# Cross-attentions with heads of 8 worked by head pairs instead of groups of four heads

## The chip, the cores and the metric

The kernel runs on the 8 cores of one Trainium2 chip. Every core takes one of the 8 batches and all weights; nothing is exchanged between cores. The time is that of the device in microseconds, on the slowest of the 8 cores, and the number quoted for a kernel is the median of its runs. TensorE (PE, with its weight loads apart as PEld), VectorE (DVE), ScalarE (ACT), GpSimd (POOL) and SyncE (SP) each run their own queue of instructions in order, and meet at semaphores.

## The reference, cut to what matters

The network has four layers, each an attention and a feed-forward part. The change touches two of the attentions: the cross-attention of layer 0 and the attention of layer 3. Both compute the same thing, with 16 heads of 8 elements, 256 query tokens and 1601 context tokens (64 wide) in each batch:

```python
q = x @ Wq                      # 256 x 128: 16 heads of 8
k, v = ctx @ Wk, ctx @ Wv       # 1601 x 128 each
attn = softmax(q @ k.T * 8 ** -0.5)   # per head, over 1601 keys
y = attn @ v                    # 256 x 128
```

The softmax is computed with the row's true maximum over all 1601 keys subtracted.

## The kernel before, in words

`split_cross` (L1321) is one such attention. Keys and queries are held in bf16 pieces whose sum carries the fp32 value. A head takes 64 partitions (8 rows for each of its 8 elements: 6 for the products of pieces, 2 spare), so a tile `kt` or `qs` of 128 partitions holds two heads, `j` = 0 in the lower half and `j` = 1 in the upper, and its middle index `g` (0 to 7) runs over head pairs.

The work goes by groups `n` of four heads, which are the pairs 2n and 2n+1. For each group:

- **Maxima** ("max", L1457 on PE, L1546 on DVE). Scores with the queries on the partitions: for each head, 2 query tiles by 4 chunks of 401 keys, which makes 32 items of 401 columns for a group. They go through a ring of PSUM banks 4 and 5 (two items, one DVE instruction of 802 elements) and bank 6 (one item, 401 elements), in turn. DVE reduces each to a column of `mx`. All items of group 0 but the last go two at a time.
- **place, cut, neg**: DVE reduces `mx` to the negated maxima (L1551), POOL cuts them into two bf16 pieces (L1585, L1587), PE turns these into rows (L1432, 8 matmuls), and ACT copies them into the two spare rows of `qs` (L1506, two copies of 2x512). With them there, a score comes out of the product with its maximum subtracted.
- **Scores** (L1445): keys on the partitions, 13 key tiles of 128 (the last has 65). One step `u` is one key tile by four heads, 4 matmuls of 256 columns into two PSUM banks; banks 0 to 3 hold two steps. ACT takes the exponentials of both banks by one instruction of 1024 elements (L1514).
- **Weigh** (L1473): 4 fp32 matmuls of the values (9 columns of `v` for a head: 8 and a one, which gives the sum) into four column groups of bank 7, accumulated over the 13 tiles. The page counts two records for each.
- **take, turn**: ACT copies bank 7 out (L1521), PE transposes it (L1481), and DVE divides by the sums (L1564, L1569).

`split_plan` (L1246) sets the order in which every engine's queue is written: key steps in slots, and the 32 maxima of group n+1 spread by the constants `LENGTH` over the 13 steps of group n, beginning 5 key tiles earlier (`LEAD`). So PE's queue alternates between scores, maxima and weigh. The maxima of group 0 come before the first scores, with DVE as their consumer. The first call (`ready`, layer 0, wq is None) has its queries in place and projects the values (L1422, five steps "vproj") between the maxima of group 0. The second call (layer 3) projects its own queries, cuts them, sends the pieces by DMA (L1395), and PE waits for these DMAs ahead of the first maxima.

`wide_cross` (L1652), the second attention of layer 1 with heads of 32, is not changed. It works by head pairs already: scores go through the three banks 0 to 2, one bank for each head, two key tiles at a time; maxima through the bank pairs 3, 4 and 5, 6; its exponentials are ACT instructions of 512 elements (L1842) and its reduces of 802 (L1856), negated maxima L1870, L1914, L1916, L1732, L1833.

## Time and profile before

| | |
|---|---|
| median of 3 runs | 664.45 us (664.27 to 666.01) |
| the profiled execution, its own time | 664.86 us |
| its span on core 1, the slowest (all cores 653.9 to 663.1 us) | 663.1 us |
| busy in the span: PE, DVE, ACT, POOL | 523.1 (79%), 336.3 (51%), 274.0 (41%), 89.9 (14%) us |
| first attention of this kind on core 1 | about 70.5 to 168 us |
| second one | about 536 to 636 us |
| HBM over the whole span | 15 GB/s |

The span is the time from the first to the last instruction on the slowest core, and 1.8 us of the execution lie around it. A record of a matmul begins when it starts streaming, and its end is modelled, so that starts of neighbouring records tell how fast PE takes them. A record of DVE or ACT overlaps the next one a little, so a run of instructions gives their distance better than one duration does. The shares of busy time are averages over some thirty stages; the two attentions have to be read by themselves.

### The profile page before, as it was taken

The page shows a single profiled execution, that of the slowest core. Times are in us where ns is not written, and L with a number is a line of the kernel's source. Part 1 is how long each engine was busy: PE and PEld are TensorE (multiplying, and loading weights), DVE is VectorE, ACT ScalarE, POOL GpSimd, SP SyncE. Part 2 cuts the span into 40 slices and gives each one's busy share as a digit, 9 for nine tenths or more (in the row PEclk, how much of TensorE's full clock was granted, in tenths as well). Part 3 has the DMA queues.
Part 4 walks back from the last instruction along what each step waited for, and adds up shares of the span by engine and source line. Part 5 has one row for each costly group of instructions (what it writes and reads, how often), then busy time and mean ns, then how long its engine had stood idle before and what let it go on. Part 6 is the DMA issues. An engine that isn't in the chain of part 4 may idle for free. (4 is left out here: it accounts for less than half of the span.)

```text
span 663.1 us, 11578 instructions; the slowest of 8 cores (653.9 to 663.1 us)
## 1 busy us (share of the span) xinstructions
PE 523.1 (79%) x4690; PEld 260.3 (39%) x4690; DVE 336.3 (51%) x634; ACT 274.0 (41%) x453; POOL 89.9 (14%) x173
## 2 busy tenths in 40 slices
PE   4299678988689779999899999776871656988854
PEld 2266322322256553454454555452441322232222
DVE  2344779970443553544444542243817247888144
ACT  3133036879022245544544434421231212577931
POOL 2420000000323450000000000114103020000012
PEclk9999659989785989999999989996585675799975
DMA  5390000000260000000000000006015400000000
GB/s 113 33 203 17 2 0 1 2 1 2 64 179 18 21 6 0 2 1 2 1 1 2 1 2 1 1 5 119 1 52 124 87 25 0 1 2 2 1 1 8
DMA packets 22162, 18.33 MB, mean 28 GB/s; under 512 B 7886, under 2 KB 18286, under 8 KB 22110
## 3 DMA queue, kind: packets, MB, share of 16 engines
q1 hardware_dynamic: 22014, 17.40, 12.6%
q8 instruction: 37, 0.61, 0.4%
q0 software_dynamic: 96, 0.20, 0.1%
q14 instruction: 15, 0.12, 0.1%
HBM read 10.12 MB, written 0.13 MB: 15 GB/s over the span
## 5 line engine op out<-in xcount | busy, mean ns | idle before, releaser
L1546 DVE TENSOR_REDUCE mx<-ps 128x2 f32<-128x802 f32 (+1 forms) x158 | 124.0, 829 | 27.6 <-PE ps L1457 26.7
L1514 ACT ACTIVATE probs<-ps 128x1024 f32<-128x1024 f32 (+1 forms) x104 | 101.5, 1041 | 23.7 <-PE ps L1445 23.4
L1856 DVE TENSOR_REDUCE mx<-ps 128x2 f32<-128x802 f32 x64 | 62.3, 991 | 78.6 <-PE ps L1707 78.6
L1842 ACT ACTIVATE probs<-ps 128x512 f32<-128x512 f32 (+1 forms) x112 | 57.3, 563 | 68.8 <-PE ps L1776 68.8
L1457 PE MATMUL ps<-kt,qs 64*128 64x401 bf16 x256 | 61.8, 402 | 20.4 <-DVE mx L1546 17.0
L1473 PE MATMUL ps<-probs,v 128*9 128x256 f32 (+1 forms) x832 | 67.6, 396 | 0.4 <-ACT probs L1514 0.4
L1755 PE MATMUL ps<-qf,kf 32*128 32x256 f32 (+1 forms) x416 | 60.3, 404 | 9.1 <-ACT probs L1842 6.2
L1707 PE MATMUL ps<-kf,qf 32*128 32x401 f32 x256 | 57.3, 542 | 0.0
L1445 PE MATMUL ps<-qs,kt 64*128 64x256 bf16 (+1 forms) x416 | 47.2, 286 | 11.3 <-ACT qs L1506 7.9
L1755 PEld LDWEIGHTS ps<-qf,kf 32*128 32x128 f32 (+1 forms) x416 | 34.9, 182 | 36.3 <-ACT probs L1842 23.1
L1457 PEld LDWEIGHTS ps<-kt,qs 64*128 64x128 bf16 x256 | 15.3, 97 | 74.3 <-DVE mx L1546 58.9
L111 PE MATMUL ps<-steady,identb 128*128 128x512 bf16 x92 | 28.5, 448 | 10.3 <-PEq L2361 4.6
L1792 PE MATMUL ps<-probs,v 128*32 128x256 f32 (+1 forms) x416 | 36.1, 396 | 0.0
L1798 PE MATMUL ps<-probs,ones_f 128*32 128x256 f32 (+1 forms) x416 | 34.8, 384 | 0.0
L1445 PEld LDWEIGHTS ps<-qs,kt 64*128 64x128 bf16 (+1 forms) x416 | 18.9, 99 | 34.3 <-ACT probs L1514 18.5
L814 ACT ACTIVATE probs<-ps 128x768 f32<-128x768 f32 (+1 forms) x16 | 14.6, 917 | 28.6 <-PE ps L731 16.8
L153 POOL TENSOR_TENSOR rstd<-var_eps,mhalf 128x1 f32<-128x1 f32 x26 | 14.4, 555 | 83.9 <-DVE var_eps L147 83.5
L1585 POOL CAST max_pieces<-negm 128x8 bf16<-128x8 f32 x8 | 1.5, 194 | 167.2 <-DVE negm L1551 167.2
L1707 PEld LDWEIGHTS ps<-kf,qf 32*128 32x128 f32 x256 | 20.6, 185 | 5.7 <-issue 3.6
L1473 PEld LDWEIGHTS ps<-probs,v 128*9 128x9 f32 (+1 forms) x832 | 12.9, 89 | 24.0 <-issue 17.9
L1500 ACT ACTIVATE v<-ps 128x432 f32<-128x432 f32 (+1 forms) x10 | 4.8, 482 | 40.9 <-PE ps L1422 40.9
L853 DVE RECIPROCAL rden<-ps 128x256 f32<-128x256 f32 x8 | 14.1, 1757 | 14.9 <-PE ps L774 14.9
(377 smaller groups left out, 768.5 us busy)
## 6 DMA issues: line engine op xcount, KB each, us to landing
kt<-k SPq DMA_DIRECT2D x12, 400.2 KB, 8.2
kt<-ones_rows SPq DMA_DIRECT2D x4, 400.2 KB, 5.2
li<-in_L_xattn_a_li_w SPq DMA_DIRECT2D x5, 256.0 KB, 4.0
ctx_s<-in_ctx_t SPq DMA_DIRECT2D x2, 400.2 KB, 5.1
qs<-q_pieces SPq DMA_DIRECT2D x9, 64.0 KB, 9.4
wq<-in_l_wq SPq DMA_DIRECT2D x2, 256.0 KB, 4.1
wk<-in_l_wk SPq DMA_DIRECT2D x2, 256.0 KB, 4.2
wv<-in_l_wv SPq DMA_DIRECT2D x2, 256.0 KB, 4.8
```

What stands on the lines that cost most here:

```text
L111: pe.matmul(k.ps[:, bank, :], k.identb[:], k.steady[:], start=True, stop=True)
L1445: ins = pe.matmul(pair[0:m, j, S * i:S * i + S], kt[half, g, P * t:P * t + m], qs[half, g, :], start=True, stop=True)
L1457: ins = pe.matmul(bank(step, i)[:, 0:CH], qs[half, g, tok:tok + P], kt[half, g, lo:lo + CH], start=True, stop=True)
L1473: ins = pe.matmul(obank[32 * jj:32 * jj + 9, :], v[0:m, t, 9 * h:9 * h + 9], pr[0:m, u % 3, at:at + S], start=(t == 0), stop=(t == KT - 1))
L1514: act.activation(pr[0:m, u % 3, :], pair[0:m].rearrange("p a n -> p (a n)"), ACT.Exp, scale=scale).then_inc(s_free, 1)
L1546: dve.tensor_reduce(mx[:, n % 2, i0:i0 + count], src, AX_X, ALU.max).then_inc(freed(step), 1)
L1707: return pe.matmul(two(of)[:, i, 0:CH], qf[r, n, tok:tok + P], kf[r, n, lo:lo + CH], start=True, stop=True)
L1755: pe.matmul(o[i][0:m, S * at:S * at + S], kf[rows(p, i), n, P * t:P * t + m], qf[rows(p, i), n, :], start=(at == 0), stop=False)
L1792: ins = pe.matmul(obank[c:c + 32, :], v[0:m, t, 32 * h:32 * h + 32], pr[0:m, ring, i, S * at:S * at + S], start=(T == 0), stop=False)
L1798: ins = pe.matmul(lbank[c:c + 32, :], ones_f[0:m, :], pr[0:m, ring, i, S * at:S * at + S], start=False, stop=(2 * T + at >= KT - 2))
L1842: act.activation(pr[0:m, s % RINGS, i, 0:wide], bank(of)[0:m, 0:wide], ACT.Exp, scale=scale).then_inc(bank_free, 1)
L1856: dve.tensor_reduce(mx[:, p % 2, i, :], two(of)[:, :, 0:CH], AX_X, ALU.max).then_inc(pair_free, 1)
```

## The change

`split_plan` is replaced by `narrow_plan`, which follows the plan of `wide_cross`. The unit is now a pair `p` of heads, of which there are 8. The 1601 keys of a pair's scores are worked in `KSTEPS` = 7 steps `T` of two key tiles (the last step has the single tile of 65 rows). A step has one bank for each of the two heads, out of three (banks 0 to 2), and ACT takes 512 elements from each. The maxima of a pair are 7 items: 6 of two heads by 512 keys (one query tile each, 1024 elements for DVE) and one with the last 65 keys of both query tiles. The items of pair p+1 stand behind the scores of steps 0 (two of them) to 5 of pair p. Only pair 0's maxima stand ahead of all scores. Weigh puts two heads by two key tiles into the four column groups, and the turn is a product with `pick`, which adds the two key tiles' sums. Place, cut, neg, take and turn happen for each pair: 8 times instead of 4 in each attention. The work of products is the same: 1601 keys by 256 queries by 16 heads, twice.

```diff
-NG = B * GT
-LEAD = 5
-LENGTH = dict(scores=0.25, weigh=0.6, qproj=0.9, kproj=0.9, vproj=1.0, neg=0.25)
...
+KSTEPS = (KT + 1) // 2
+PAIRS = H // 2
+RINGS = 4
+WCH = 4 * CH
...
+def narrow_plan(ready):
+    values = [("bank", "vproj", s) for s in range(5)]
+    plan = [] if ready else [("bank", "qproj"), ("qsplit",), ("qsend",)] + values
+    for T in range(KSTEPS):
+        plan.append(("pair", "max", 0, T))
+        if ready and T < 5:
+            plan.append(values[T])
+    plan += [("cut", 0), ("bank", "neg", 0)]
+    for p in range(PAIRS):
+        for T in range(KSTEPS):
+            maxes = [] if p + 1 == PAIRS else [("max", p + 1, i) for i in ((0, 1), (2,), (3,), (4,), (5,), (6,), ())[T]]
+            plan.append(("scores", p, T, tuple(maxes)))
+            if T == KSTEPS - 2 and p + 1 < PAIRS:
+                plan.append(("cut", p + 1))
+            if T:
+                plan.append(("weigh", p, T - 1))
+            elif p:
+                plan += [("weigh", p - 1, KSTEPS - 1), ("take", p - 1)]
+            if T == 3 and p:
+                plan.append(("pair", "turn", p - 1))
+        if p + 1 < PAIRS:
+            plan.append(("bank", "neg", p + 1))
+    plan += [("weigh", PAIRS - 1, KSTEPS - 1), ("take", PAIRS - 1), ("pair", "turn", PAIRS - 1)]
...
+        def bank(of):
+            return k.ps[:, banks[of] % 3, :]
+        def two(of):
+            return k.ps[:, 3 + 2 * (pairs[of] % 2):5 + 2 * (pairs[of] % 2), :]
+        def wait_bank_reuse(pe, of):
+            if banks[of] >= 3:
+                pe.wait_ge(bank_free, banks[of] - 2)
+        def wait_pair_reuse(pe, of):
+            if pairs[of] >= 2:
+                pe.wait_ge(pair_free, pairs[of] - 1)
...
+            def max_products(of):
+                g, T = of[1], of[2]
+                wait_pair_reuse(pe, of)
+                for i in range(2):
+                    if T < 6:
+                        tok, lo = P * (T // 3), BANK * (T % 3)
+                        ins = pe.matmul(two(of)[:, i, :], qs[half(i), g, tok:tok + P], kt[half(i), g, lo:lo + BANK], start=True,
+                                        stop=True)
+                    else:
+                        for qt in range(QT):
+                            ins = pe.matmul(two(of)[:, i, P * qt:P * qt + last_rows], qs[half(i), g, P * qt:P * qt + P],
+                                            kt[half(i), g, 3 * BANK:LC], start=True, stop=True)
+                ins.then_inc(pair_full, 1)
...
+                            for qt in range(QT):
+                                ins = pe.matmul(bank(of)[CC * i:CC * i + 2, P * qt:P * qt + P], pc[:, p % 2, qt, i, :],
+                                                k.identb[:], start=True, stop=True)
+                    ins.then_inc(bank_full, 1)
...
+                elif kind == "scores":
+                    p, T, items = step[1:]
+                    wait_bank_reuse(pe, ("scores", p, T, 1))
+                    if T == 0:
+                        wait_bank_free(pe, ("neg", p))
+                    for at, t in enumerate(tiles_of(T)):
+                        m = rows_in(t)
+                        for i in range(2):
+                            ins = pe.matmul(bank(("scores", p, T, i))[0:m, S * at:S * at + S], kt[half(i), p, P * t:P * t + m],
+                                            qs[half(i), p, :], start=True, stop=True)
+                            if t == tiles_of(T)[-1]:
+                                ins.then_inc(bank_full, 1)
+                    for of in items:
+                        max_products(of)
...
+                    p, T = step[1], step[2]
+                    ring = column(p, T) % RINGS
+                    if p == 0 and T == 0:
+                        wait_bank_free(pe, ("vproj", 4))
+                        pe.wait_ge(o_clear, 1)
+                    if T == 0 and p:
+                        pe.wait_ge(taken, p)
+                    wait_bank_free(pe, ("scores", p, T, 1))
+                    for at, t in enumerate(tiles_of(T)):
+                        m = rows_in(t)
+                        for i in range(2):
+                            c, h = 32 * (2 * i + at), 2 * p + i
+                            ins = pe.matmul(obank[c:c + 9, :], v[0:m, t, 9 * h:9 * h + 9], pr[0:m, ring, i, S * at:S * at + S],
+                                            start=(T == 0), stop=(2 * T + at >= KT - 2))
...
+                elif kind == "pair":
+                    p, of = step[2], step[1:]
+                    if p == 0:
+                        pe.wait_ge(picked, 1)
+                    pe.wait_ge(taken, p + 1)
+                    wait_pair_reuse(pe, of)
+                    for qt in range(QT):
+                        ins = pe.matmul(two(of)[:, 0, 18 * qt:18 * qt + 18], oc[:, p % 2, P * qt:P * qt + P],
+                                        pick[:].rearrange("p i e -> p (i e)"), start=True, stop=True)
+                    ins.then_inc(pair_full, 1)
...
+                elif kind == "scores":
+                    p, T = step[1], step[2]
+                    s, m, wide = column(p, T), rows_in(2 * T), S * len(tiles_of(T))
+                    if s >= RINGS:
+                        act.wait_ge(pv_done, s - RINGS + 1)
+                    for i in range(2):
+                        of = ("scores", p, T, i)
+                        wait_bank_full(act, of)
+                        act.activation(pr[0:m, s % RINGS, i, 0:wide], bank(of)[0:m, 0:wide], ACT.Exp,
+                                       scale=scale).then_inc(bank_free, 1)
...
+                    p = step[1]
+                    act.wait_ge(pv_done, KSTEPS * (p + 1))
+                    if p >= 2:
+                        act.wait_ge(pair_full, pairs["turn", p - 2] + 1)
+                    act.activation(oc[:, p % 2, :], obank, ACT.Copy).then_inc(taken, 1)
...
+            def reduce(of):
+                h, T = of[1] % 2, of[2]
+                dve.wait_ge(pair_full, pairs[of] + 1)
+                if T < 6:
+                    dve.tensor_reduce(mx[:, h, 4 * (T // 3) + T % 3, :], two(of), AX_X, ALU.max).then_inc(pair_free, 1)
+                else:
+                    dve.tensor_reduce(mx[:, h, 3:8:4, :].rearrange("p q i -> p i q"),
+                                      two(of)[:, :, 0:QT * P].rearrange("p i (q n) -> p i q n", n=P)[:, :, :, 0:last_rows],
+                                      AX_X, ALU.max).then_inc(pair_free, 1)
+            dve.memset(obank, 0.0).then_inc(o_clear, 1)
...
+                elif kind == "cut":
+                    p = step[1]
+                    dve.wait_ge(pair_free, pairs["max", p, KSTEPS - 1] + 1)
+                    if p >= 2:
+                        dve.wait_ge(cut, 2 * p - 2)
+                    dve.tensor_reduce(negm[:, p % 2, :, :], mx[:, p % 2, :, :].rearrange("p (q c) j -> p q j c", c=4), AX_X,
+                                      ALU.max, negate=True).then_inc(placed, 1)
...
+                    yb = two(of)[:, 0, 0:18 * QT].rearrange("p (q i e) -> p q i e", q=QT, i=2)
...
+                    dve.tensor_tensor(y[:, :, 16 * p:16 * p + 16].rearrange("p q (i e) -> p q i e", e=8), yb[:, :, :, 0:8],
+                                      rden[:].rearrange("p q (i e) -> p q i e", e=1).broadcast_to([P, QT, 2, 8]),
+                                      ALU.mult).then_inc(pair_free, 1)
...
+            cols = k.ident[:].rearrange("p (i a e) -> p i a e", i=2, a=2)
+            pool.tensor_tensor(pick[:], cols[:, :, 0, 0:9], cols[:, :, 1, 0:9], ALU.add).then_inc(picked, 1)
```

PE's queue in the first attention, about the place where the second unit's negated maxima go in (`identb,max_pieces` is neg, `qs,kt` into 256 columns is scores, `kt,qs` is maxima, `probs,v` is weigh). Before, group 1:

```order
L1445 MATMUL ps<-qs,kt_30 65x256 x4
L1457 MATMUL ps<-kt_30,qs 128x401 x2
L1473 MATMUL ps<-probs,v 9x256 x4
L1457 MATMUL ps<-kt_30,qs 128x401
L1432 MATMUL ps<-identb,max_pieces 2x128 x8
L1473 MATMUL ps<-probs,v 9x256 x4
L1457 MATMUL ps<-kt_30,qs 128x401 x2
L1445 MATMUL ps<-qs,kt_30 128x256 x4
```

With the change, pair 1:

```order
L1371 MATMUL ps<-kt_30,qs 128x65 x4
L1429 MATMUL ps<-probs,v 9x256 x4
L1410 MATMUL ps<-qs,kt_30 65x256 x2
L1429 MATMUL ps<-probs,v 9x256 x4
L1394 MATMUL ps<-identb,max_pieces 2x128 x4
L1410 MATMUL ps<-qs,kt_30 128x256 x4
L1367 MATMUL ps<-kt_30,qs 128x512 x4
L1429 MATMUL ps<-probs,v 9x256 x2
L1410 MATMUL ps<-qs,kt_30 128x256 x4
L1367 MATMUL ps<-kt_30,qs 128x512 x2
L1429 MATMUL ps<-probs,v 9x256 x4
```

Between neg and the next scores there stood a weigh step and two maxima; now nothing does, and the first maxima of the next pair stand behind those scores.

DVE's queue from the start of the attention to the first negated maxima. Before:

```order
L1546 TENSOR_REDUCE mx<-ps 128x2 x16
L1551 TENSOR_REDUCE negm<-mx 128x8
L1556 MEMSET ps 128x256
L1546 TENSOR_REDUCE mx<-ps 128x2
L1546 TENSOR_REDUCE mx<-ps 128x1
```

With the change, and on to the third pair's:

```order
L1486 TENSOR_REDUCE mx<-ps 128x2 x6
L1488 TENSOR_REDUCE mx<-ps 128x2x2
L1514 TENSOR_REDUCE negm<-mx 128x4
L1486 TENSOR_REDUCE mx<-ps 128x2 x6
L1488 TENSOR_REDUCE mx<-ps 128x2x2
L1514 TENSOR_REDUCE negm<-mx 128x4
L1486 TENSOR_REDUCE mx<-ps 128x2 x5
L1522 RECIPROCAL rden<-ps 128x4
L1524 TENSOR_TENSOR y_15<-ps,rden 128x2x16
L1486 TENSOR_REDUCE mx<-ps 128x2
L1488 TENSOR_REDUCE mx<-ps 128x2x2
L1514 TENSOR_REDUCE negm<-mx 128x4
```

Sixteen reduces ahead of the first negated maxima have become seven, and from the third pair on a turn stands between the fifth and the sixth.

## Rows read from the trace of the kernel before

**Rows 1.** Stages of the two attentions, by busy time; columns as headed:

```profile
core 1: us, PE busy (x) PEld busy (x) DVE busy (x) ACT busy (x) POOL busy (x), PEclk, DMA share, GB/s
70.00:93.60 23.60, 15.60 (x71) 6.92 (x72) 17.68 (x22) 3.59 (x7) 0.40 (x2) 0.54 0.00 1
93.60:152.50 58.90, 52.44 (x581) 16.73 (x582) 46.20 (x69) 42.81 (x47) 1.20 (x6) 0.92 0.01 1
```

**Rows 2.** Timeline, start of the first attention: start us, us, engine, line, operation:

```profile
70.53 1.63 PEld L1422 LDWEIGHTS ps<-wcv,ctx_s 65*128 65x128 f32 x12 [1.02 <-issue]
...
72.99 5.49 DVE L1546 TENSOR_REDUCE mx<-ps 128x2 f32<-128x802 f32 x6 [2.75 <-PE ps L1457]
...
93.61 0.80 PE L1445 MATMUL ps<-qs,kt 64*128 64x256 bf16 x5 [1.39 <-ACT qs L1506]
```

**Rows 3.** Timeline, the second attention: first maxima, table load, first scores, last take:

```profile
541.81 0.52 PE L1457 MATMUL ps<-kt,qs 64*128 64x401 bf16 x4 [2.36 <-DMA qs<-q_pieces]
...
561.60 1.28 ACT L1514 ACT_TABLE_LOAD   x1
561.73 0.80 PE L1445 MATMUL ps<-qs,kt 64*128 64x256 bf16 x5 [1.39 <-ACT qs L1506]
...
634.22 0.39 ACT L1521 ACTIVATE ot<-ps 128x256 f32<-128x256 f32 x1 [0.80 <-PE ps L1473]
```

**Rows 4.** Timeline, the takes of groups 1, 2 and 3 in the first attention:

```profile
135.21 0.38 ACT L1521 ACTIVATE ot<-ps 128x256 f32<-128x256 f32 x1 [1.37 <-PE ps L1473]
153.56 0.39 ACT L1521 ACTIVATE ot<-ps 128x256 f32<-128x256 f32 x1 [1.22 <-PE ps L1473]
166.57 0.39 ACT L1521 ACTIVATE ot<-ps 128x256 f32<-128x256 f32 x1 [0.80 <-PE ps L1473]
```

**Rows 5.** Timeline, scores and their exponentials in group 0, a dense stretch of group 1:

```profile
105.28 0.38 PE L1445 MATMUL ps<-qs,kt 64*128 64x256 bf16 x4
...
105.77 1.02 ACT L1514 ACTIVATE probs<-ps 128x1024 f32<-128x1024 f32 x1 [1.02 <-PE ps L1445]
...
118.01 0.39 PE L1445 MATMUL ps<-qs,kt 64*128 64x256 bf16 x4 [0.48 <-ACT probs L1514]
118.24 0.33 PE L1457 MATMUL ps<-kt,qs 64*128 64x401 bf16 x2
118.50 0.62 PE L1473 MATMUL ps<-probs,v 128*9 128x256 f32 x8
118.68 1.48 DVE L1546 TENSOR_REDUCE mx<-ps 128x2 f32<-128x802 f32 x2 [0.28 <-PE ps L1457]
...
119.05 0.34 PE L1457 MATMUL ps<-kt,qs 64*128 64x401 bf16 x1
```

**Rows 6.** Timeline, group 3, which has no maxima beside it:

```profile
153.84 11.94 ACT L1514 ACTIVATE probs<-ps 128x1024 f32<-128x1024 f32 x13
```

**Rows 7.** Timeline, a pair's end in the unchanged `wide_cross`:

```profile
301.86 1.08 ACT L1842 ACTIVATE probs<-ps 128x512 f32<-128x512 f32 x2 [1.20 <-PE ps L1776]
...
302.45 0.17 DVE L1870 TENSOR_REDUCE negm<-mx 128x4 f32<-128x16 f32 x1
...
302.96 0.22 POOL L1916 TENSOR_TENSOR max_pieces<-negm,max_pieces 128x4 bf16<-128x4 f32 x1
...
304.40 0.29 PE L1732 MATMUL ps<-identb,max_pieces 128*128 128x128 bf16 x2
...
304.72 0.38 ACT L1833 ACTIVATE neg_rows<-ps 128x256 bf16<-128x256 f32 x1 [0.52 <-PE ps L1732]
```

**Rows 8.** Stages around a fall of the granted clock, columns as in rows 1:

```profile
133.00:134.00 1.00, 0.32 (x6) 0.10 (x5) 0.63 (x2) 0.83 (x2) 0.00 (x0) 1.00 0.00 0
...
137.00:138.00 1.00, 1.00 (x12) 0.13 (x8) 0.52 (x1) 1.00 (x2) 0.00 (x0) 0.50 0.00 0
```

**Rows 9.** Timeline of core 2, the takes of its groups 1 and 2:

```profile
132.26 0.38 ACT L1521 ACTIVATE ot<-ps 128x256 f32<-128x256 f32 x1 [1.37 <-PE ps L1473]
149.14 0.39 ACT L1521 ACTIVATE ot<-ps 128x256 f32<-128x256 f32 x1 [1.22 <-PE ps L1473]
```

More of the change, by code:

```diff
@@ L1604, in rows_in @@
     return min(P, LC - P * t)
+def narrow_plan(ready):
[21 more added lines that the diff above has]
+    plan += [("weigh", PAIRS - 1, KSTEPS - 1), ("take", PAIRS - 1), ("pair", "turn", PAIRS - 1)]
+    banks, pairs = {}, {}
+    for step in plan:
+        if step[0] == "bank":
+            banks[step[1:]] = len(banks)
+        elif step[0] == "pair":
+            pairs[step[1:]] = len(pairs)
+        elif step[0] == "scores":
+            for i in range(2):
+                banks["scores", step[1], step[2], i] = len(banks)
+            for of in step[3]:
+                pairs[of] = len(pairs)
+    return plan, banks, pairs
```

430 lines of the change are left out of this document (127 added, 303 removed).

## The prediction

> **What bounds the kernel now.** I began with the busy time by stage, since the page's shares are means over the whole network. Before the first scores of an attention of this kind, DVE is busy for 17.68 of 23.60 us and the granted clock is 0.54, nearly the lower of its levels, 1.2 GHz [rows 1]. This is the start: DVE takes its reduces back to back, and PE waits. In the next 58.90 us, three groups, PE is busy 52.44 and DVE 46.20 us, at a clock of 0.92 [rows 1]. So a head pair (half a group) costs 58.90 / 6 = 9.8 us there, no engine is far from full, and PE is the nearest. The last group has no maxima beside it: its exponentials run 13 in 11.94 us, 0.91 us apart, and ACT sets the pace [rows 6]. From the first scores to the last take the attention needs 166.57 - 93.61 = 73.0 us, the second one 634.22 - 561.73 = 72.5 us [rows 2 to 4]. I look for the change in these three parts: the start, the middle, the last unit.
>
> **Prices.** Six reduces of 802 elements take 5.49 us and one lasts 0.98: they are 0.90 apart [rows 2]. One of 802 and one of 401 take 1.48, so the 401 last 0.58 and an element costs (0.98 - 0.58) / 401 = 1.0 ns [rows 2, 5]. The trace has no reduce of 1024: by that slope it lasts 1.21 us at a distance of 1.13 (bounds: 0.90, and twice the 401's, 1.16). The small one of 260 lasts 0.43. On PE a scores step holds the queue 0.23 us, a maxima pair 0.26 (0.30 with 512 columns), a weigh step 0.55; from maxima to reduce pass 0.44 (0.49 with 512), from scores to exponential 0.49 [rows 5]. A pair of exponentials of 512 takes 1.08 us [rows 7], the two 0.49 apart against 0.91 for one of 1024 [rows 6]. Negated maxima: from DVE's place to the end of POOL's cut 302.45 to 303.18, 0.73 us; from neg to ACT 0.32 for two matmuls (0.37 for four); a copy 0.38 [rows 7].
>
> **The start gets shorter.** Sixteen reduces become six of 1024 and one of 260. In the second attention PE's first maxima stay where the DMAs put them, 541.81 [rows 3]. Reduces: 541.81 + 0.49 + 6 x 1.13 + 0.43 = 549.5; cut 550.3; neg at the low clock 0.6, two copies 0.76, 0.1 to the scores: 551.7 instead of 561.73, **-10.0 us**. The two value projections that move ahead of the DMA wait cost nothing: PE stands idle there for 2.36 us [rows 3], and they need some 1.3; without that cover they would cost those 1.3. In the first attention the maxima now open the block at 70.5, where the value projections began [rows 2]. These (12 weight loads for two of them in 1.63 us [rows 2]) now stand between all maxima. At the full clock DVE still paces: scores at 80.6. At the low one a projection and a maxima pair need some 2.2 us, scores at 83.9. The clock was low there [rows 1], with PE less busy than it will be, so I take 83.0 instead of 93.61: **-10.5 us** (bounds -9.7 and -13.0).
>
> **The middle gets longer.** This is the step that decides. Pair p+1's maxima stand behind the first scores of pair p, and these wait for pair p's negated maxima. So DVE's work on a pair and the way back through POOL, PE and ACT follow one another once for each pair, and nothing of the next pair can be reduced meanwhile. From a pair's first scores: maxima at 0.23, first reduce 0.72, the fifth at 0.72 + 4 x 1.13 = 5.24, the turn's two small operations 6.37 to 6.77 (0.40, two of the 0.17 kind [rows 7] with a wait between them). The sixth item's bank pair comes free with the fifth reduce at 6.45, its reduce starts at 7.0; the last one starts at 8.13 and ends at 8.56; place and cut till 9.33. On PE the weigh step ahead of neg waits for the sixth exponential pair and ends at 9.4. Neg 9.4, ACT 9.77, two copies 10.53, next scores 10.65: with a semaphore's delay **10.7 us a pair**. Low bound 10.3, if neither the sixth item nor the weigh step is late; high bound 11.2, if one more weigh step (0.55 [rows 5]) lies in the way. Before, neg was covered by a weigh step and two maxima, and DVE went on to the next group's items meanwhile.
>
> What lies beside this: ACT has 12 x 0.49 + 2 x 0.28 + 0.76 + 0.39 = 7.6 us a pair, 0.9 more than before, and would cost 7 us an attention only if ACT became the bound. PE's 56 weigh steps instead of 52 lie in its waits.
>
> The first pair has no turn (10.1 at the full clock). The low clock adds to it: in the second attention an estimate of 2.6 with the table load of 1.28 [rows 3], in the first 1.1. The last pair: six steps of one exponential, PE's answer and 0.49, some 1.14 each, with take, two last exponentials and weigh 9.1 us. **First attention**: 11.2 + 6 x 10.7 + 9.1 = 84.5 against 73.0, **+11.5**. **Second**: 12.7 + 64.2 + 9.1 = 86.0 against 72.5, **+13.5**.
>
> **Sum**: -10.5 - 10.0 + 11.5 + 13.5 = +4.5 us. The profiled execution took 664.86, so 669.4; the median of the runs is 0.4 lower, and I predict **669.0**.
>
> **A rule weighed.** DVE's instructions for maxima fall from 79 to 56 an attention at equal elements. A group's 32 items are 10.7 reduces of 802 and as many of 401, some 0.90 and 0.50 apart: 14.9 us. Two pairs are 2 x (6 x 1.13 + 0.33) = 14.2 us. That 0.7 us a group is DVE time which the chain above doesn't give back. The Trainium skill ("Perfetto Trace Analysis", "Optimizing Scalar/DVE Operations") says that fewer, larger operations raise the throughput of a saturated engine. By that rule the middle should shorten; the trace agrees on the price of an instruction, but DVE is busy for only 46.20 of 58.90 us [rows 1].
>
> **Rivals.** A measurement of this kernel tells a change of about 0.3%, 2 us, from none.
>
> *The chain at its floor, faster.* With 10.3 a pair and the first attention's start at the full clock: first -13.0 + (10.1 + 61.8 + 9.1 - 73.0) = -5.0, second -10.0 + (12.4 + 61.8 + 9.1 - 72.5) = +0.8; together -4, **660.5**. It decides from the pair's price: below 10.3 us the starts win, as 4.5 / 12 = 0.37. For it: denser PE at the start. Against: every number in the chain is a smooth one, and none allows for a late semaphore.
>
> *The clock falls at the pairs' ends, slower still.* In the stretch ahead of the fall, PE was busy 0.32 us of one (133 to 134), and the clock then stood at 0.50 [rows 8]; that group took 153.56 - 135.21 = 18.35 us [rows 4], on core 2 without it 149.14 - 132.26 = 16.88 [rows 9]. So a fall costs 1.5 us. The change has an idle stretch of about 1 us from neg to scores, 14 times instead of 6. Falls at half of them: 7 x 1.5 = 10 us, **679**; at all, 690. Against: most ends before, of much the same kind, caused none. The Trainium skill ("TensorE: Matmul & The Clock Gate", "A second HAM failure mode: psum-queue depth-cycling") has a kernel whose short pauses between groups of matmuls make the clock go up and down; by that rule this rival is the likely one, and the trace bears it out at one end.
>
> *DVE runs through, much faster.* Where the larger reduces alone set the pace, as by the first rule, a pair costs 6 x 1.13 + 0.33 + 0.17 + 0.40 = 7.7 us, the main part 7 x 7.7 + 9.1 = 63.0, and the sum is -10.0 - 9.5 - 20.5 = -40, **625**. The order of PE's queue speaks against it.
>
> *Gains and costs cancel*: within 2 us of 664.45. The change then does what it says, and only the sum is nothing.
>
> **Chances.** My forecast (666.5 to 673) 0.45; falling clock 0.19; cancelled 0.13; floor 0.21; DVE through 0.02. Slower 0.64, same 0.13, faster 0.23. The pair's price alone, 10.3 to 11.2, moves the sum by -5 to +6; down to the floor with its better start it is 659, up to half the ends with a fall it is 680, and that range leaves out some 2 in 10.
>
> **What would show it.** Seven reduces, and first scores near 83 and 552 us; pairs 10.7 us apart by ACT's takes; at each pair's end DVE idle for about 2.8 us and PE for about 1 us between neg and scores, ended by ACT's copies; the last take some 9 us after the last pair's first scores; granted clock near 1.0 in the middle. Wrong: takes under 10.3 us apart, reduces that run on during neg, or a clock under 0.9 in the middle.

## The result, and the profile after

| | before | after |
|---|---|---|
| time of the slowest core, us (median, lowest to highest) | 665.22 (664.27 to 666.01), 4 runs | 673.62 (670.72 to 675.65), 4 runs |
| span, mean of the 8 cores, us | 658.0 in the profiled execution; 657.0 to 661.8, mean 659.4, in 22 more | 667.0 in the profiled one; 664.5 to 667.5, mean 666.1, in all four |

The ratio is 1.0124 with a 95% interval of 1.0075 to 1.0172, that is +8.3 us (+5.0 to +11.4): slower, where +4.5 had been forecast. The profiled execution took 675.65 us. In some executions of these kernels one die runs at a lower clock: the ratios, intervals and mean spans leave these out, while a time in us is the median of all executions.

**The start** got shorter as forecast. Timeline of the kernel after, core 1, second attention:

```profile
541.73 0.61 PE L1367 MATMUL ps<-kt,qs 64*128 64x512 bf16 x4 [1.59 <-DMA qs<-q_pieces]
542.16 6.88 DVE L1486 TENSOR_REDUCE mx<-ps 128x2 f32<-128x1024 f32 x6 [3.21 <-PE ps L1367]
548.96 0.42 DVE L1488 TENSOR_REDUCE mx<-ps 128x4 f32<-128x260 f32 x1
549.41 0.17 DVE L1514 TENSOR_REDUCE negm<-mx 128x4 f32<-128x16 f32 x1
550.69 0.76 ACT L1461 ACTIVATE qs<-ps 2x256 bf16<-2x256 f32 x2 [10.05 <-PE ps L1394]
551.47 1.28 ACT L1471 ACT_TABLE_LOAD   x1
551.59 0.61 PE L1410 MATMUL ps<-qs,kt 64*128 64x256 bf16 x4 [0.95 <-ACT qs L1461]
```

Six reduces take 6.88 us, so they are 1.13 apart, and the first scores start at 551.59 (forecast 551.7; before 561.73 [rows 3]). The first attention on this core, its first weight load and its first scores:

```profile
72.80 0.12 PEld L1367 LDWEIGHTS ps<-kt,qs 64*128 64x128 bf16 x2 [1.02 <-issue]
...
83.19 0.61 PE L1410 MATMUL ps<-qs,kt 64*128 64x256 bf16 x4 [0.95 <-ACT qs L1461]
```

The scores stand near the forecast 83.0 (before 93.61 [rows 2]), but by chance: the block opened at 72.80 and not at 70.5. Its start takes 10.4 us where 83.0 - 70.5 = 12.5 had been forecast. On three cores it takes 10.3 to 10.4, on five 12.7 to 13.7, on the mean 12.1.

**The middle** is the chain that the prediction drew. One pair of the first attention on core 1, from the same timeline; PE's weight loads and the steps in between are left out:

```profile
114.37 0.28 PE L1394 MATMUL ps<-identb,max_pieces 128*2 128x128 bf16 x4
114.70 0.76 ACT L1461 ACTIVATE qs<-ps 2x256 bf16<-2x256 f32 x2 [0.21 <-PE ps L1394]
115.60 0.40 PE L1410 MATMUL ps<-qs,kt 64*128 64x256 bf16 x4 [0.95 <-ACT qs L1461]
115.82 0.61 PE L1367 MATMUL ps<-kt,qs 64*128 64x512 bf16 x4
...
116.25 5.75 DVE L1486 TENSOR_REDUCE mx<-ps 128x2 f32<-128x1024 f32 x5 [2.62 <-PE ps L1367]
...
117.05 0.39 ACT L1478 ACTIVATE oc<-ps 128x256 f32<-128x256 f32 x1
...
121.01 0.59 PE L1439 MATMUL ps<-pick,oc 128*128 128x18 f32 x4 [0.28 <-DVE mx L1486]
...
121.92 0.17 DVE L1522 RECIPROCAL rden<-ps 128x4 f32<-128x4 f32 x1
122.12 0.19 DVE L1524 TENSOR_TENSOR y<-ps,rden 128x32 f32<-128x32 f32 x1
122.49 1.23 DVE L1486 TENSOR_REDUCE mx<-ps 128x2 f32<-128x1024 f32 x1 [0.17 <-PE ps L1367]
123.63 0.42 DVE L1488 TENSOR_REDUCE mx<-ps 128x4 f32<-128x260 f32 x1
```

The brackets are the idle time of the engine just before the row and what ended it. DVE does nothing for 2.62 us once a pair, until the next pair's first maxima; these stand behind the scores, and PE waits for those 0.95 us, until ACT has written the negated maxima. Busy time by engine of that pair, take to take, and of the whole stretch from the first scores to the take before the last:

```profile
core 1: us, PE busy (x) PEld busy (x) DVE busy (x) ACT busy (x) POOL busy (x), PEclk, DMA share, GB/s
83.20:159.50 76.30, 62.92 (x718) 21.97 (x718) 54.11 (x68) 57.38 (x120) 2.73 (x14) 0.96 0.01 1
106.43:117.05 10.62, 8.71 (x106) 3.14 (x102) 7.76 (x11) 8.10 (x19) 0.39 (x2) 1.00 0.01 2
```

No engine is full: PE 8.71, ACT 8.10, DVE 7.76 of 10.62 us. The takes of middle pairs are 10.62 us apart on every core (forecast 10.7; before 9.8 from a mean over groups [rows 1]). The granted clock is 1.00 throughout this pair.

In the last pair of the second attention, 10.1 us pass from its first scores to the take at 636.29; 9.1 had been forecast:

```profile
626.15 0.40 PE L1410 MATMUL ps<-qs,kt 64*128 64x256 bf16 x4 [0.95 <-ACT qs L1461]
```

**Behind the attentions** stands a cost that the prediction does not have. The kernel after, core 1, the work behind the last take:

```profile
636.29 0.38 ACT L1478 ACTIVATE oc<-ps 128x256 f32<-128x256 f32 x1 [0.70 <-PE ps L1429]
636.73 0.62 PE L1439 MATMUL ps<-pick,oc 128*128 128x18 f32 x4 [0.48 <-ACT oc L1478]
638.12 0.42 PE L2025 MATMUL ps<-ident,y 128*128 128x128 f32 x1 [0.77 <-PEq L1301]
638.91 0.79 PE L2033 MATMUL ps<-wo,xt 128*128 128x128 f32 x2 [0.37 <-ACT xt L2065]
```

In the kernel before, the same steps behind its last take at 634.22 [rows 3] are:

```profile
634.66 0.44 PE L1481 MATMUL ps<-ident,ot 128*128 128x128 f32 x2 [0.56 <-ACT ot L1521]
635.99 0.30 PE L2085 MATMUL ps<-ident,y 128*128 128x128 f32 x1 [0.89 <-PEq L1334]
636.65 0.49 PE L2093 MATMUL ps<-wo,xt 128*128 128x128 f32 x2 [0.37 <-ACT xt L2125]
```

The turn takes 0.62 instead of 0.44 us because it has other matmuls (four by `pick` instead of two transposes); the clock is still 1.00 there, and from the take to the transpose behind it (L2025, L2085) pass 1.83 instead of 1.77 us. The projection takes 0.79 instead of 0.49 us for the same two matmuls: the clock falls earlier, measured from the take. Windows of 1 us of the kernel after, columns as above, show PE's work thin out and the clock fall in the last pair, and fall again behind the take:

```profile
627.00:628.00 1.00, 0.48 (x6) 0.12 (x4) 0.00 (x0) 1.00 (x4) 0.00 (x0) 0.96 0.00 0
628.00:629.00 1.00, 0.96 (x8) 0.13 (x8) 0.00 (x0) 0.97 (x2) 0.00 (x0) 0.50 0.00 0
...
637.00:638.00 1.00, 0.35 (x4) 0.25 (x3) 0.37 (x2) 0.00 (x0) 0.00 (x0) 1.00 0.00 0
638.00:639.00 1.00, 0.51 (x2) 0.25 (x2) 0.00 (x0) 0.28 (x1) 0.00 (x0) 0.58 0.00 0
```

Its fall comes some 2 us behind the take at 636.29. In the kernel before the clock is still 1.00 some 4 us behind the take at 634.22; the window in which it falls:

```profile
638.00:639.00 1.00, 0.11 (x1) 0.00 (x0) 0.88 (x5) 0.00 (x0) 0.56 (x1) 0.75 0.00 0
```

Put together, as means over the 8 cores of the two profiled executions. Each part is read on every core, from the first weight load of the first block, the first reduce of the second, the first scores and the last take of each:

| part, us | before | after | change | forecast |
|---|---|---|---|---|
| first attention, start of its block to first scores | 22.7 | 12.1 | -10.6 | -10.5 |
| second attention, first reduce to first scores | 19.5 | 9.4 | -10.1 | -10.0 |
| first attention, first scores to last take | 71.9 | 84.9 | +13.0 | +11.5 |
| second attention, the same | 72.6 | 84.6 | +12.0 | +13.5 |
| last take of the first to the next stage's operands (L385) | 15.6 | 16.4 | +0.8 | 0 |
| last take of the second to the end | 28.8 | 29.8 | +1.0 | 0 |
| sum | | | +6.1 | +4.5 |

The mean span grew by 666.1 - 659.4 = 6.7 us, so 0.6 lie in none of these parts, less than the 4.8 us over which the kernel before varies in this number. (The spans of the two profiled executions differ by 9.0 us: 2.9 of these lie in stages that the change does not touch.) The slowest core, which is the metric, takes 7.3 us more than the mean span after and 6.1 before; with these 1.2 us it is 7.9 of the +8.3.

### The profile page after: what moved, and what is told of

It reads as the page before. It is cut to its first block and busy times, and to the rows that moved or that the text cites. A ratio compares the mean times of both kernels' runs of the same rounds, so it can differ in the third digit from the quotient of the medians.

```text
span 673.8 us, 11780 instructions; the slowest of 8 cores (661.8 to 673.8 us)
## 1 busy us (share of the span) xinstructions
PE 526.6 (78%) x4738; PEld 267.7 (40%) x4738; DVE 331.5 (49%) x604; ACT 290.5 (43%) x597; POOL 93.8 (14%) x191
## 5 line engine op out<-in xcount | busy, mean ns | idle before, releaser
L1486 DVE TENSOR_REDUCE mx<-ps 128x2 f32<-128x1024 f32 x96 | 111.7, 1217 | 45.6 <-PE ps L1367 45.5
L1471 ACT ACTIVATE probs<-ps 128x512 f32<-128x512 f32 (+1 forms) x224 | 113.9, 563 | 35.3 <-PE ps L1410 34.3
L1782 ACT ACTIVATE probs<-ps 128x512 f32<-128x512 f32 (+1 forms) x112 | 57.3, 563 | 69.1 <-PE ps L1716 69.1
L1429 PE MATMUL ps<-probs,v 128*9 128x256 f32 (+1 forms) x832 | 71.6, 394 | 3.8 <-ACT probs L1471 3.0
L1410 PE MATMUL ps<-qs,kt 64*128 64x256 bf16 (+1 forms) x416 | 44.5, 287 | 18.1 <-ACT qs L1461 15.2
L1367 PE MATMUL ps<-kt,qs 64*128 64x512 bf16 x192 | 38.0, 416 | 10.2 <-DVE mx L1486 6.0
L111 PE MATMUL ps<-steady,identb 128*128 128x512 bf16 x92 | 30.4, 472 | 10.3 <-PEq L2301 4.6
L1410 PEld LDWEIGHTS ps<-qs,kt 64*128 64x128 bf16 (+1 forms) x416 | 13.4, 96 | 61.2 <-ACT probs L1471 42.9
L1542 POOL CAST max_pieces<-negm 128x4 bf16<-128x4 f32 x16 | 3.0, 188 | 161.5 <-DVE negm L1514 161.5
L853 DVE RECIPROCAL rden<-ps 128x256 f32<-128x256 f32 x8 | 14.1, 1757 | 18.5 <-PE ps L774 18.5
L1854 POOL CAST max_pieces<-negm 128x4 bf16<-128x4 f32 x8 | 1.6, 200 | 148.0 <-DVE negm L1810 148.0
L1716 PE MATMUL ps<-neg_rows,ones_b 2*128 2x512 bf16 (+1 forms) x112 | 20.6, 361 | 0.0
```

Of the source, the lines that this page charges most:

```text
L111: pe.matmul(k.ps[:, bank, :], k.identb[:], k.steady[:], start=True, stop=True)
L1367: ins = pe.matmul(two(of)[:, i, :], qs[half(i), g, tok:tok + P], kt[half(i), g, lo:lo + BANK], start=True, stop=True)
L1410: ins = pe.matmul(bank(("scores", p, T, i))[0:m, S * at:S * at + S], kt[half(i), p, P * t:P * t + m], qs[half(i), p, :], start=True, stop= ...
L1429: ins = pe.matmul(obank[c:c + 9, :], v[0:m, t, 9 * h:9 * h + 9], pr[0:m, ring, i, S * at:S * at + S], start=(T == 0), stop=(2 * T + at >= ...
L1471: act.activation(pr[0:m, s % RINGS, i, 0:wide], bank(of)[0:m, 0:wide], ACT.Exp, scale=scale).then_inc(bank_free, 1)
L1486: dve.tensor_reduce(mx[:, h, 4 * (T // 3) + T % 3, :], two(of), AX_X, ALU.max).then_inc(pair_free, 1)
```

## The experiments

Ten kernels, each a small edit of the kernel after the change. "Takes" are the distances between ACT's takes of two middle pairs: they don't depend on what the rest of the network does. Where middle pairs of one kernel differ, it is said.

**e1: the next pair's maxima one step earlier.** Two items of the next pair stand ahead of neg, the rest one step earlier each, so that DVE has reduces to do while the negated maxima go through POOL, PE and ACT.

```diff
-    plan += [("cut", 0), ("bank", "neg", 0)]
+    plan += [("cut", 0), ("pair", "max", 1, 0), ("pair", "max", 1, 1), ("bank", "neg", 0)]
...
-            maxes = [] if p + 1 == PAIRS else [("max", p + 1, i) for i in ((0, 1), (2,), (3,), (4,), (5,), (6,), ())[T]]
+            unit, i = (p + 1, T + 2) if T < 5 else (p + 2, T - 5)
+            maxes = [("max", unit, i)] if unit < PAIRS else []
...
-            if T == KSTEPS - 2 and p + 1 < PAIRS:
+            if T == 4 and p + 1 < PAIRS:
```

> The maxima of pair p+2 begin behind the scores of the last two steps of pair p (one item a step throughout), so DVE has work while pair p+1's negated maxima go through POOL, PE and ACT. Theory 'chain' (reduces and the way back follow one another once a pair, 10.62 us between takes in the changed kernel): the takes come 9.2 to 9.6 us apart, PE's queue being next, and the kernel takes about 657 us, against 673 for the change and 665 before. Theory 'PE's queue' (the matmuls with their waits add up to 10.6 us whatever stands where): takes stay 10.5 us or more apart and the time stays at 671 or more.

Measured: takes 9.65 us apart, a little above the expected band; mean span 654.0 and 654.7 in two runs against 666.1. So 0.97 us a pair come back, 12 x 0.97 = 11.6 of the 11.7 us by which the mean span falls. The two runs took 662.54 and 664.95 us, where about 657 had been expected, and are too few for an interval, so the takes carry this reading. DVE still waits twice in a pair (0.58 and 0.94 us on core 4), and PE's wait of 0.95 us is still there.

**e2: cover for PE's wait.** The last weigh step and the take of a pair are moved behind neg, ahead of the next scores.

```diff
-            elif p:
-                plan += [("weigh", p - 1, KSTEPS - 1), ("take", p - 1)]
...
         if p + 1 < PAIRS:
             plan.append(("bank", "neg", p + 1))
+        plan += [("weigh", p, KSTEPS - 1), ("take", p)]
...
```

> The last weigh step of a pair and its take move ahead of the next pair's first scores, behind neg, where PE idles for 1.2 us; no instruction is added or dropped. Theory 'chain': the idle time on PE is covered but the chain through DVE is not shorter, takes stay 10.5 to 10.7 us apart, time within 2 us of the changed kernel's. Theory 'PE's queue': half a microsecond of PE work leaves the loop, takes 10.1 us apart, 12 pairs and 6 to 7 us less.

Measured: 1.0125 of the kernel before (1.0039 to 1.0211), 675.0 us, takes 10.62 apart: no gain. Its timeline, core 1:

```profile
130.27 0.61 PE L1428 MATMUL ps<-probs,v 65*9 65x256 f32 x4
130.43 0.76 ACT L1460 ACTIVATE qs<-ps 2x256 bf16<-2x256 f32 x2 [0.21 <-PE ps L1393]
131.21 0.38 ACT L1477 ACTIVATE oc<-ps 128x256 f32<-128x256 f32 x1
131.33 0.40 PE L1409 MATMUL ps<-qs,kt 64*128 64x256 bf16 x4 [0.46 <-ACT qs L1460]
131.55 0.61 PE L1366 MATMUL ps<-kt,qs 64*128 64x512 bf16 x4
...
131.98 1.23 DVE L1485 TENSOR_REDUCE mx<-ps 128x2 f32<-128x1024 f32 x1 [2.61 <-PE ps L1366]
```

PE's wait shrank from 0.95 to 0.46 us, and DVE's stayed: 2.61 for 2.62. PE has work to spare at the rim of the chain; what it does in a wait doesn't shorten the way from DVE back to DVE.

**e3: the turn two steps later**, so that the pair before's turn no longer stands between two maxima reduces.

```diff
-            if T == 3 and p:
+            if T == 5 and p:
                 plan.append(("pair", "turn", p - 1))
```

> The turn goes from step 3 to step 5 of a pair, so that DVE does it behind the negated maxima, in its idle time. Theory 'chain': the 0.40 us of the turn and the late bank pair leave the chain, the fifth and sixth reduce come 1.13 instead of 1.71 us apart, takes 10.0 to 10.1 us apart, 6 to 7 us less than the changed kernel. Theory 'PE's queue' or an ACT bound: no change beyond 0.1 us a pair.

Measured: takes 10.10 apart; 1.0026 of the kernel before (0.9984 to 1.0068), 668.63 us; mean span 658.9, 7.2 less than after the change. 0.52 us a pair are what the turn costs DVE's chain: its two operations, and the wait of the sixth item behind them. But not every pair is 10.10 long. In 6 of the 16 attentions (8 cores, two each; five of the six are the first on their core) some middle pairs take 10.7 to 11.2 us, and the mean granted clock of these pairs is 0.81 to 0.93 instead of 1.00. Two takes of core 4, and the stretches between them in which the clock falls:

```profile
102.26 0.39 ACT L1478 ACTIVATE oc<-ps 128x256 f32<-128x256 f32 x1
113.39 0.38 ACT L1478 ACTIVATE oc<-ps 128x256 f32<-128x256 f32 x1 [0.71 <-PE ps L1429]
...
110.00:111.00 1.00, 0.08 (x2) 0.11 (x4) 0.00 (x0) 0.76 (x3) 0.00 (x0) 0.85 0.00 0
111.00:112.00 1.00, 1.00 (x8) 0.40 (x7) 0.00 (x1) 0.41 (x1) 0.00 (x0) 0.50 0.00 0
```

PE waits 0.95 us for the negated maxima there, as in the kernel after the change, and this time the granted clock falls in the wait.

**e4: one more reduce on DVE.** The third item is reduced a second time, into a tile that nobody reads.

```diff
                 if T < 6:
+                    if T == 2:
+                        dve.tensor_reduce(spare[:], two(of), AX_X, ALU.max)
                     dve.tensor_reduce(mx[:, h, 4 * (T // 3) + T % 3, :], two(of), AX_X, ALU.max)
```

> One reduce of each pair (the third item) is done twice, the first time into a tile that nobody reads. DVE is idle for 2.6 us of each pair's 10.62 in the changed kernel, so by busy time there is room. Theory 'chain': all of the 1.13 us shows, takes 11.7 to 11.8 us apart, 14 of 16 pairs on the path and two starts, in all 16 to 18 us more than the changed kernel. Any theory by which DVE has slack: takes stay 10.6 us apart.

Measured: takes 11.75 apart, +1.13; 692.56 us, 1.0419 of the kernel before (1.0341 to 1.0498), so 18.9 us above the kernel after the change, a little more than expected. In every attention one to four middle pairs are longer still, 12.6 to 12.8 us, at a mean granted clock of 0.86 or 0.87. Its DVE timeline, core 1:

```profile
104.19 1.22 DVE L1487 TENSOR_REDUCE spare<-ps 128x2 f32<-128x1024 f32 x1
105.32 3.48 DVE L1489 TENSOR_REDUCE mx<-ps 128x2 f32<-128x1024 f32 x3
...
110.89 0.17 DVE L1517 TENSOR_REDUCE negm<-mx 128x4 f32<-128x16 f32 x1
113.67 2.35 DVE L1489 TENSOR_REDUCE mx<-ps 128x2 f32<-128x1024 f32 x2 [2.62 <-PE ps L1368]
```

DVE idles 2.62 us as before and still passes the whole 1.13 of the added reduce on to the pair. An engine that is busy 7.76 of 10.62 us is on the path all the same: its idle time is the rest of its own loop.

**e5: spare work for PE in the last pair.** One matmul of 512 columns whose result nobody reads, in each step of the last pair.

```diff
                     for of in items:
                         max_products(of)
+                    if p == PAIRS - 1:
+                        if T == 0:
+                            wait_pair_reuse(pe, ("turn", p))
+                        stay_busy(pe, k, 4 + 2 * (pairs["turn", p] % 2), 1)
```

> The last pair of each attention gets one spare matmul of 512 columns a step, into a bank that nobody reads. Theory 'clock behind': in the changed kernel the last pair leaves PE idle between its steps, the granted clock falls to 1.2 GHz by its end, and from the last take to the end of the kernel it takes 29.8 us instead of 28.8 before; with the spare matmuls it is 28.8 to 29.0 again, the last pair takes no longer than 8.8 us, and the kernel takes 1.5 to 2.5 us less than the changed one. Rival: the last microsecond is the longer turn (products with pick instead of transposes) and not the clock; then it stays at 29.7 or 29.8.

Measured: 1.0107 of the kernel before (1.0075 to 1.0138), 672.11 us; mean span 665.1. That is 1.5 and 1.0 us below the kernel after the change, not clear of the spread of either. The last pair takes 8.08 us from take to take on every core, against 7.7 to 9.7 after the change, and the stage behind the first attention is back at 15.6 us (mean of the cores; 16.4 after the change, 15.6 before). But the tail behind the second attention is 29.7 on seven cores (29.2 on one), not the 28.8 to 29.0 expected. Its timeline, core 1:

```profile
634.65 0.39 ACT L1482 ACTIVATE oc<-ps 128x256 f32<-128x256 f32 x1 [0.70 <-PE ps L1433]
635.09 0.62 PE L1443 MATMUL ps<-pick,oc 128*128 128x18 f32 x4 [0.48 <-ACT oc L1482]
636.48 0.30 PE L2029 MATMUL ps<-ident,y 128*128 128x128 f32 x1 [0.77 <-PEq L1301]
637.14 0.80 PE L2037 MATMUL ps<-wo,xt 128*128 128x128 f32 x2 [0.37 <-ACT xt L2069]
```

The transpose still runs at full clock (0.30), the projection no longer (0.80). So the fall is moved by a fraction of a microsecond and not behind the projections.

**e6: one more exponential on ACT**, of 512 elements a pair, into a tile that nobody reads.

```diff
                         wait_bank_full(act, of)
+                        if T == 2 and i == 0:
+                            act.activation(spare[:], bank(of), ACT.Exp, scale=scale)
```

> One more exponential of 512 elements in each pair, into a tile that nobody reads. Theory 'chain' (DVE's reduces and the way back): ACT has 3 us of slack in a pair, takes stay 10.6 to 10.7 us apart. Theory 'smaller exponentials' (224 instructions of 512 instead of 104 of 1024 made ACT the bound): takes 11.1 us apart or more.

Measured: takes 10.62, unchanged, with ACT busy 8.59 instead of 8.10 us a pair. Only one execution (674.06 us, mean span 664.0) can be compared, too few for a ratio, so the takes carry this reading. ACT isn't the bound.

**e7: e1, and neg as soon as the next pair's maxima are cut.**

```diff
+            if T == 5 and p + 1 < PAIRS:
+                plan.append(("bank", "neg", p + 1))
             if T == 3 and p:
                 plan.append(("pair", "turn", p - 1))
-        if p + 1 < PAIRS:
-            plan.append(("bank", "neg", p + 1))
```

> As e1_lead (takes 9.65 us apart), and neg is written two steps earlier, behind the weigh step of step 5, so that POOL, PE and ACT finish the negated maxima beside the last steps of the pair. With nothing on the way back left in the loop, PE's queue should set it: 7 weigh steps 3.9, scores 1.5, maxima 2.0, neg and turn 1.0 give 8.4 us, takes 8.4 to 8.8 us apart, and spans 13 us a core below e1_lead. If another chain holds (scores, exponential, scores over three banks), takes stay above 9.2 us.

Measured: **652.2 us**, 0.9791 of the kernel before (0.9736 to 0.9845); takes 9.03 apart, above the expected 8.4 to 8.8, and the mean span is 10.4 us below e1's, not 13. One pair of it, take to take, core 1:

```profile
109.43:118.46 9.03, 8.45 (x106) 2.94 (x102) 7.96 (x11) 7.95 (x18) 0.39 (x2) 1.00 0.01 2
```

PE is now busy for 8.45 of 9.03 us.

This kernel also tells what makes the tail longer. Behind the second attention it is 28.9 to 29.0 us on two cores and 29.3 to 29.8 on six, with the same instructions and the same turn of 0.62 us. The projection on core 0 (tail 28.94) and on core 1 (29.83):

```profile
615.75 0.49 PE L2034 MATMUL ps<-wo,xt 128*128 128x128 f32 x2 [0.37 <-ACT xt L2066]
...
616.23 0.79 PE L2034 MATMUL ps<-wo,xt 128*128 128x128 f32 x2 [0.37 <-ACT xt L2066]
```

On core 0 the granted clock is 1.00 until the projections are over, on core 1 it is 0.56 in the second microsecond behind the take and 0.50 from then on. So the tail's last microsecond is the clock and not the turn.

**e8: e7 with the spare matmuls of e5.**

> e7_lead_neg_early with the spare matmuls of e5_warm_tail in the last pair. As e7, and behind each attention 1 us less: about 643 to 650 us, below both the kernel before and the changed one.

Measured: 652.43 us, 0.9781 of the kernel before (0.9732 to 0.983): no gain over e7, and above the expected 643 to 650. In its profiled execution (664.01 us, cores 6 and 7 late) the tail is 28.9 to 29.0 us on seven cores, three of them among cores 0 to 3, against two in e7, but the last pair takes 8.08 instead of 7.75 us, as the spare matmuls lie in its way.

**e9: e7 with one spare matmul of 512 columns a pair.**

```diff
                     if T == 0:
                         wait_bank_free(pe, ("neg", p))
+                    if T == 2:
+                        stay_busy(pe, k, banks["scores", p, T, 0] % 3, 1)
```

> The kernel of e7 with one spare matmul of 512 columns (0.22 us of PE's queue) ahead of the third scores step of every pair; nothing of what is computed changes. In e7 PE is busy for 8.45 of a pair's 9.03 us, DVE for 7.96 and ACT for 7.95. Theory that PE's own stream sets e7's pace: a pair grows by 0.2 to 0.3 us to 9.2 to 9.35, 12 pairs by 2.4 to 3.6 us. Rival, that DVE's chain (with its waits around the turn) sets it and PE has slack: takes stay 9.03 to 9.1 apart.

Measured: takes 9.35 apart; 654.48 us, 0.9835 of the kernel before (0.9771 to 0.9898). The spare matmul holds PE's queue for 0.32 us and not the expected 0.22; PE's busy time grew by 0.32 us, and so did the pair:

```profile
109.43:118.78 9.35, 8.77 (x107) 3.04 (x103) 7.96 (x11) 7.95 (x19) 0.39 (x2) 1.00 0.01 2
```

**e10: e7 with the turn of e3**, behind neg.

> The kernel of e7 with the turn of the pair before moved behind neg, into the sixth scores step. If PE's stream is the bound, its instructions are the same ones and takes stay 9.0 to 9.1 apart, within 1 us of e7's 652.2 us. If the place of the turn between two reduces on DVE holds the pair up, as it did by 0.52 us in the kernel after the change (e3), takes come 8.5 to 8.8 apart and the time falls to 645 to 649 us.

Measured: **646.98 us**, 0.9702 of the kernel before (0.9632 to 0.9772); takes 8.67 apart. One pair, core 1:

```profile
107.83:116.51 8.68, 8.46 (x106) 3.12 (x102) 7.93 (x11) 7.96 (x19) 0.39 (x2) 1.00 0.01 2
```

Its PE work is that of e7, 8.46 us, in a pair that is 0.36 us shorter. So neither theory holds e7 alone: a spare matmul in its third step went straight into the pair (e9), and moving the turn took 0.36 us out (e10). The reading that fits both is that the path through a pair of e7 ran over PE in one part and over DVE around the turn in another; it is argued from these two runs, not shown. With e10 PE has 0.2 us a pair left; e10 is the best version tried, faster than both kernels.

## Why the prediction came out as it did

**Prices: right.** A reduce of 1024 lasts 1.22 us, forecast 1.21, at a distance of 1.13, forecast 1.13; the small one 0.42 to 0.43, forecast 0.43.

**The starts: right.** -10.6 and -10.1, forecast -10.5 and -10.0. In the first attention the cores differ by 3.4 us, near the two clock cases of the prediction (10.1 and 13.4 us from the start of the block; measured 10.3 to 13.7). The forecast lay between them by a choice, and so does the mean, 12.1 for 12.5.

**The pair: right in mechanism and size.** 10.62 for 10.7, DVE's idle 2.62 for 2.8, PE's wait 0.95 for 1. ACT's busy time, 8.10 for 7.6, was too low, without effect on the path. e2, e4 and e6 show that it is a chain through DVE and the way back: work may be added to ACT or moved on PE without effect, and on DVE it counts in full. e1 opens the chain at its weakest place, the maxima that wait for scores with which they have nothing to do, and takes out 0.97 us a pair; e7 takes out the way back too. The order of PE's queue was the cost, not the pairs or the larger reduces: e10 keeps both and is 3% faster than the kernel before.

**The attentions' own terms: errors that cancel.** First scores to last take was forecast as 84.5 and 86.0 us and is 84.9 and 84.6. For the second attention's first pair I had allowed 2.6 us for the low clock and the table load. On core 1 its first copy stands at 550.69 and the next pair's at 561.54, 10.85 us apart instead of 12.7 (mean of the cores 10.8): the load at 551.47 lies beside the first scores and maxima. Against this stands the last pair, 9.1 us from its first scores to its take by the forecast and 10.0 and 10.1 as means of the cores, which also misses the sign that was named for it. The prediction priced it at the full clock; the clock falls in it (628 to 629 on core 1). On the two cores where it does not fall in the first attention (3 and 6), the pair takes 9.2. The six middle pairs give 0.5 us back. For the first attention the forecast after was near, but the time before was core 1's, 73.0, and the mean of the cores is 71.9: the increase came out 1.1 too small by the choice of a core. Together the four terms are +4.3, forecast +4.5; so close a sum of these errors is luck.

**The step that failed: the sum ended with the attentions.** It costed the work behind each at nothing. Measured, +0.8 and +1.0 us stand there. The last pair no longer has dense work: PE is busy 0.48 of 1 us at its start (627 to 628), the clock falls and comes back, and it falls again 2 us behind the take, ahead of the projections. This term was not mis-sized, it was missing: +1.8 us, of +8.3 - 4.5 = 3.8. That the clock is the cause of the longer tail behind the second attention is shown by e7's cores, 28.9 or 29.8 us by where it falls. That the thin last pair makes it fall is less sure. The last pair itself has a clock under 1.00 in 14 of 16 attentions of the kernel after the change, and in only one of 16 in e10, whose last pair is as thin. e5, with PE kept busy there, gave only 0.2 us in this tail, while e8, with the same spare work, had 28.9 to 29.0 on seven cores where e7 had it on two. Behind the first attention e5's mean is 15.6 us again, but over three cores at 14.1 to 14.2 and five at 16.1 to 16.8; in the kernel after the change it is two at 15.0 and six at 16.8 to 17.0. One execution of each does not settle what moves a core from one to the other.

**The rest of +8.3.** 0.6 us of the mean span are in no part. 1.2 us are the slowest core's, which stands 6.0 to 9.4 us above the mean in the changed kernels (means of each; 10.1 in e6's one run) and 5.7 to 6.4 in three sets of runs of the kernel before. Single runs of the kernel before have 4.4 to 9.2, so the 1.2 us may be scatter. Starts of the first attention that differ by 3.4 us between cores could do that too (before they were alike, 19.3 us from reduce to copy on every core), but no experiment was made on it: it stays open. The parts that were read, +6.1, lie inside the interval (+5.0 to +11.4).

**The rivals.** *The floor*: 10.3 did not come; the late sixth item and the turn cost what the chain said, and e3 shows it: with the turn out of their way the pair is 10.10. *Falls at the pairs' ends*: not in this kernel, but near. PE's wait of 0.95 us came in every pair, every middle pair of every core took 10.6 us, and the granted clock is 1.00 over the pair shown and 0.96 from the first scores to the seventh take, with the low part in the first pair. In e3, where the same wait comes every 10.10 us, the clock fell in middle pairs of 6 of 16 attentions and such a pair mostly took 1.0 us more, and e4 has such pairs in every attention. The rule of the Trainium skill ("TensorE: Matmul & The Clock Gate", "A second HAM failure mode: psum-queue depth-cycling") on short pauses was its support: the trace of the kernel after the change does not bear it out in the middle pairs, those of e3 and e4 do. The prediction gave no reason why the change itself would be spared except that most ends before had been, and none was found. *DVE runs through*: refuted, DVE idles 2.62 us a pair. By "Optimizing Scalar/DVE Operations" in the Trainium skill's "Perfetto Trace Analysis" fewer and larger operations serve a saturated engine; DVE was busy 7.76 of 10.62 us, so the trace is a case outside that rule's condition, and in e10, where the chain is open, the same larger reduces fit in 8.67 us. *Gains and costs cancel*: the starts gave 20.7 us back, against 25.0 from the scores to the takes, so near, but not there.

## What to carry to other kernels

Draw the loop through all engines and ask which step of the next unit waits for this one without needing it: two items of lead in one queue were worth 0.97 us of 10.62, and covering the visible wait on PE was worth nothing. An engine's idle time says nothing about whether it is on the path; one added operation does (1.13 us added, 1.13 us later; 0.5 us of ACT added, none later). And a sum over the changed stage must go on to the work behind it, which may find a lower clock than before. Last, takes of all pairs on all cores are worth reading, and not those of one: a fall of the clock comes in some pairs of some cores only.

## What the runs showed of the hardware

- A wait of 0.95 us on PE in each 10.62 us, with PE busy for 8.71 us, left the granted clock at 1.00 in all middle pairs of one profiled execution; in e3, with the same wait in each 10.10 us, it did so in 10 of 16 attentions, and in the other six it fell in some pairs (on core 4 to 0.85 and then 0.50 in that wait), which then took about 1.0 us more.
- In e7 PE's busy shares in the 9 us ahead of the last take of the second attention are the same on cores 0 and 1, to 0.01; 2 us behind the take the granted clock was 1.00 on the one and 0.50 on the other.
- At the lower level of the clock small fp32 matmuls behind an attention take 0.79 instead of 0.49 us for two, and since they alternate with ACT and DVE, the fall costs 0.9 to 1.0 us over the tail (28.9 or 29.8 us in e7).
- A spare matmul of 512 columns held PE's queue for 0.32 us and lengthened a pair by 0.32 (e9).
